# Projection on a weight column: from VectorE passes to TensorE products

## What was changed

The weight column is loaded with channels on the partitions. TensorE transposes each normalized column into two PSUM banks; after each group of four, ScalarE copies both banks to a double-buffered tile `now_t` and takes the sum over the nodes along with the copy, and TensorE multiplies the copied tile, as weights, with the weight column. The mean comes from the seven partial sums. VectorE copies the finished `h` from PSUM. Sixteen matmuls on zeros run ahead of the loop.

```diff
@@ -437,8 +439,8 @@
             hi_lines = [e.sb(f"hi_line{i}", [128, GI * QW], BF16) for i in range(2)]
             with ExitStack() as products:
                 f = Memory(nc, products, "gcn_")
-                prod = f.sb("prod", [P, 2, D])
                 now = f.sb("now", [P, 2, D])
+                now_t = f.sb("now_t", [128, 2, K, 4 * P])
             hi_lines.append(e.sb("hi_line2", [128, GI * QW], BF16))
             with ExitStack() as early:
                 f = Memory(nc, early, "gcn_")
...
@@ -470,7 +472,8 @@
 
             @block.sync
             def _(sp):
-                sp.dma_start(gcn_w[:], io["L0_gnn_gcn_w"].rearrange("d o -> o d").broadcast_to([P, D])).then_inc(gcn_in, 16)
+                for k in range(K):
+                    sp.dma_start(gcn_w[:, k:k + 1], io["L0_gnn_gcn_w"][k * 128:(k + 1) * 128, :]).then_inc(gcn_in, 16)
                 sp.dma_start(gcn_b[:], io["L0_gnn_gcn_b"].unsqueeze(0).broadcast_to([P, 1])).then_inc(gcn_in, 16)
                 sp.dma_start(w1[:], io["L0_gnn_w1"].rearrange("(k p) r -> p k r", p=128)).then_inc(gate_in, 16)
                 sp.dma_start(w2[:], io["L0_gnn_w2"]).then_inc(gate_in, 16)
...
@@ -534,10 +537,16 @@
                         act.wait_ge(now_used, j - 1)
                     act.activation(now[:, j % 2, :], c.x[:, j, :], ACT.Identity, bias=shift[:, j:j + 1],
                                    scale=small[:, 1, j:j + 1]).then_inc(now_ready, 1)
-                act.wait_ge(mean_sum, 1)
-                act.activation(mean_row[:], ps_gate[0:1, 0:D], ACT.Identity, scale=1.0 / N).then_inc(mean_row_ready, 1)
-                act.wait_ge(mean_turned, 1)
-                act.copy(mean[:], ps_gate[:, D:D + K]).then_inc(mean_ready, 1)
+                    if j + 1 in GROUP_ENDS:
+                        g = GROUP_ENDS.index(j + 1)
+                        act.wait_ge(now_used, j + 1)
+                        for k in range(K):
+                            act.activation(now_t[:, g % 2, k, 0:(j % 4 + 1) * P], looked[2 + k][:, 0:(j % 4 + 1) * P], ACT.Identity,
+                                           accum_out=group_sum[:, k, g:g + 1]).then_inc(now_t_ready, 1)
+                act.wait_ge(now_t_ready, K * len(NODE_GROUPS))
+                for k in range(K):
+                    ins = act.activation(group_sum_n[:, k, :], group_sum[:, k, :], ACT.Identity, scale=1.0 / N, accum_out=mean[:, k:k + 1])
+                ins.then_inc(mean_ready, 1)
                 act.wait_ge(var_ready, 2)
                 act.activation(std[:, 1, :], deg[:], ACT.Sqrt).then_inc(std_ready, 1)
                 act.wait_ge(table_out, 48)
...
@@ -578,12 +587,30 @@
                         ins = pe.transpose(bank[:, k * 128:(k + 1) * 128], rows[:, k, :], c.ident[:])
                 ins.then_inc(src_turned, 1)
 
+                keep_warm(pe, c, looked[0], 16)
+
+                def product_h(g):
+                    pe.wait_ge(now_t_ready, K * (g + 1))
+                    for j in range(*NODE_GROUPS[g]):
+                        for k in range(K):
+                            pe.matmul(parts[0][0:P, IG + j:IG + j + 1], now_t[:, g % 2, k, j % 4 * P:(j % 4 + 1) * P], gcn_w[:, k:k + 1],
+                                      start=(k == 0), stop=(k == K - 1))
+
                 for j in range(J):
                     pe.wait_ge(now_ready, j + 1)
-                    ins = pe.matmul(ps_gate[0:1, 0:D], c.ones[0:P, 0:1], now[:, j % 2, :], start=(j == 0), stop=(j == J - 1))
+                    if j % 4 == 0 and j:
+                        pe.wait_ge(now_t_ready, K * (j // 4))
+                    for k in range(K):
+                        ins = pe.transpose(looked[2 + k][:, j % 4 * P:(j % 4 + 1) * P], now[:, j % 2, k * 128:(k + 1) * 128], c.ident[0:P, 0:P])
                     ins.then_inc(now_used, 1)
-                pe.wait_ge(now_used, J)
-                pe.sem_inc(mean_sum, 1)
+                    if j + 1 in GROUP_ENDS:
+                        g = GROUP_ENDS.index(j + 1)
+                        if g == 1:
+                            pe.wait_ge(gcn_in, 48)
+                            pe.wait_ge(hot_ready, 1)
+                        if g:
+                            product_h(g - 1)
+                product_h(len(NODE_GROUPS) - 1)
 
                 for i in range(BI):
                     pe.wait_ge(hot_ready, i + 1)
...
@@ -591,10 +618,6 @@
                         ins = pe.matmul(parts[0][:, g:g + 1], hot[:, g, :], ones_b[:], start=True, stop=True)
                 ins.then_inc(counted, 1)
 
-                pe.wait_ge(mean_row_ready, 1)
-                for k in range(K):
-                    ins = pe.matmul(ps_gate[:, D + k:D + k + 1], mean_row[:, k * 128:(k + 1) * 128], c.ones[0:1, 0:1], start=True, stop=True)
-                ins.then_inc(mean_turned, 1)
                 pe.wait_ge(mean_ready, 1)
                 pe.wait_ge(gate_in, 64)
                 for k in range(K):
...
@@ -725,6 +748,8 @@
                 link(v.tensor_copy(lo2[:], twice(parts[2][:, 0:IG])))
                 v.wait_ge(counted, 1)
                 v.tensor_copy(per_item[:, 0:IG], parts[0][:, 0:IG]).then_inc(per_item_ready, 1)
+                link(v.tensor_copy(h[:], parts[0][0:P, IG:IG + J]))
+                v.sem_inc(h_done, 1)
                 v.wait_ge(dst_line_out, 16)
                 v.wait_ge(hi_out, 16)
                 link(v.tensor_tensor(halves(lo_hot[:]), by_two(lo2[:], IG, J2), row_two(IG, J2), ALU.is_equal))
...
@@ -746,16 +771,7 @@
 
                 to_nodes(1)
                 v.tensor_scalar(deg[:], node_sum[:], 1.0, None, ALU.add).then_inc(var_ready, 1)
-                v.wait_ge(gcn_in, 32)
-                for j in range(J):
-                    if j >= 2:
-                        v.wait_ge(chain, link.n + j - 1)
-                    v.scalar_tensor_tensor(prod[:, j % 2, :], c.x[:, j, :], small[:, 0, j:j + 1], gcn_w[:],
-                                           ALU.subtract, ALU.mult, accum_out=h[:, j:j + 1]).then_inc(chain, 1)
-                link.loop_end(J)
-                v.wait_ge(chain, link.n)
-                link(v.tensor_tensor(h[:], h[:], small[:, 1, :], ALU.mult))
-                v.sem_inc(h_done, 1)
+                v.wait_ge(gcn_in, 48)
                 compare(0)
                 compare(1)
                 v.wait_ge(hidden_sum, 1)
```

More of the change, by code:

```diff
@@ L78 @@
 NODE_GROUPS = tuple((j, min(j + 4, J)) for j in range(0, J, 4))
+GROUP_ENDS = tuple(j1 for _, j1 in NODE_GROUPS)
 class Link:
@@ L381, in block_gcn @@
         std = m.sb("std", [P, 2, J])
-        gcn_w = m.sb("gcn_w", [P, D])
+        gcn_w = m.sb("gcn_w", [128, K])
         gcn_b = m.sb("gcn_b", [P, 1])
@@ L395, in block_gcn @@
         b2 = m.sb("b2", [1, D])
-        mean_row = m.sb("mean_row", [1, D])
+        group_sum = m.sb("group_sum", [128, K, len(NODE_GROUPS)])
+        group_sum_n = m.sb("group_sum_n", [128, K, len(NODE_GROUPS)])
         mean = m.sb("mean", [128, K])
@@ L421, in block_gcn @@
         var_ready, std_ready, shift_ready = m.sem("var_ready"), m.sem("std_ready"), m.sem("shift_ready")
-        now_ready, now_used, mean_sum, mean_row_ready = (m.sem(n) for n in ("now_ready", "now_used", "mean_sum", "mean_row_ready"))
-        mean_turned, mean_ready = m.sem("mean_turned"), m.sem("mean_ready")
+        now_ready, now_used, mean_ready = (m.sem(n) for n in ("now_ready", "now_used", "mean_ready"))
         hidden_sum, hidden_ready = m.sem("hidden_sum"), m.sem("hidden_ready")
@@ L427, in block_gcn @@
             m.sem(n) for n in ("hot_ready", "counted", "per_item_ready", "item_rows_turned", "item_rows_ready", "nodes_summed"))
+        now_t_ready = m.sem("now_t_ready")
         hot_t_ready, looked_up, looked_free = m.sem("hot_t_ready"), m.sem("looked_up"), m.sem("looked_free")
```

## The computation

```python
x = _layernorm(x)                                   # 3125 x 256
chn_mean = x.mean(0)                                # all nodes are one graph
gate = sigmoid(relu(chn_mean @ w1 + b1) @ w2 + b2)
h = x @ gcn_w                                       # gcn_w is 256 x 1
deg = segment_sum(ones, dst) + 1
dis = rsqrt(deg)
spa = sigmoid(segment_sum(h[src] * dis[src] * dis[dst], dst) + gcn_b)   # with self loops
out = x * spa + x + x * gate
```

## The kernel as it stood

| | before |
|---|---|
| three runs, us | 1757.36, 1759.27, 1770.12 (median 1759.27) |
| profiled execution, time beside span, us | 1753.48, 1751.7 |
| busy over the span: PE, PEld, DVE, ACT, POOL, us | 1217.0, 876.9, 1240.8, 345.7, 907.9 |
| mean granted TensorE clock, whole span | 0.82 |
| granted clock, 39 to 56 us / 56 to 70 us / 70 to 120 us | 1.00 / 0.60 / 0.50 |
| DVE busy, 39 to 56 / 56 to 70 / 70 to 81 / 81 to 91 us | 17.00 / 14.00 / 8.70 / 9.81 |
| ACT busy in the same stretches, us | 12.85 / 0.24 / 0.39 / 0.00 |

### Profiler output for the unedited kernel

The page is one execution under the profiler, slowest core; times in us unless marked ns, Lnnn a source line. Parts: engine busy times, 40 slices in busy tenths (PEclk is TensorE's granted clock), DMA queues, the critical chain, the costliest instruction groups (busy, mean ns, idle before and its releaser), DMA issues. The chain is left out here.

```text
span 1751.7 us, 28975 instructions
## 1 busy us (share of the span) xinstructions
PE 1217.0 (69%) x8186; PEld 876.9 (50%) x8187; DVE 1240.8 (71%) x2861; ACT 345.7 (20%) x800; POOL 907.9 (52%) x914
## 2 busy tenths in 40 slices
PE   1676658888876699991724777666666645899990
PEld 0365634444432599990613333344433324799990
DVE  6988578898887677775456888766666677444444
ACT  1203400000000244440300111110111102344440
POOL 2000177777771366660067777777777710455540
PEclk9655679999998799995755988877677767899995
DMA  5062022322140244446379443434343426122228
GB/s 138 2 217 84 19 38 37 75 62 37 32 134 2 64 135 137 131 131 162 130 251 330 119 107 107 107 106 107 107 107 107 107 73 248 55 69 72 69 64 227
DMA packets 81835, 188.49 MB, mean 108 GB/s; under 512 B 20798, under 2 KB 38852, under 8 KB 81084
## 3 DMA queue, kind: packets, MB, share of 16 engines
q0 software_dynamic: 38960, 86.81, 19.1%
q1 hardware_dynamic: 42784, 100.68, 18.4%
HBM read 156.44 MB, written 31.39 MB: 107 GB/s over the span
## 5 line engine op out<-in xcount | busy, mean ns | idle before, releaser
L1757 POOL DMA_INDIRECT windows_ring<-z_table,tables_src_i x415 | 399.9, 964 | 176.5 <-issue 124.2
L1781 PE MATMUL windows_part<-windows_ring,windows_prob 128*125 128x257 f32 x830 | 318.2, 519 | 157.1 <-DVE windows_acc L1874 141.5
L1781 PEld LDWEIGHTS windows_part<-windows_ring,windows_prob 128*125 128x125 f32 x830 | 184.1, 249 | 290.9 <-issue 263.5
L987 POOL DMA_INDIRECT gat_edges_ring<-h_table,gcn_ids_src_i x256 | 243.5, 951 | 82.3 <-issue 77.8
L1018 PE MATMUL gat_edges_ps_sum<-gat_edges_payload,gat_edges_hi_hot 128*125 128x500 f32 x512 | 236.3, 617 | 59.9 <-DVE gat_edges_payload L1101 59.9
L1419 PEld LDWEIGHTS L_ffn_ps_h<-L_ffn_xs_t,L_ffn_w_now 128*128 128x128 f32 x1728 | 210.4, 194 | 17.1 <-DVE L_ffn_w_now L1484 6.2
L1419 PE MATMUL L_ffn_ps_h<-L_ffn_xs_t,L_ffn_w_now 128*128 128x128 f32 x1728 | 214.8, 278 | 5.6 <-DVE L_ffn_xs_t L1489 3.7
L1380 POOL DMA_INDIRECT L_ffn_xs<-x_rows,L_ffn_from_i x108 | 121.5, 1125 | 167.2 <-DVE L_ffn_to_i L1232 134.9
L1429 PE MATMUL L_ffn_ps_y<-L_ffn_w_all,L_ffn_hidden_s 128*128 x864 | 204.0, 379 | 0.0
L1391 POOL DMA_INDIRECT y_rows<-L_ffn_y,L_ffn_to_i x108 | 127.2, 1177 | 144.5 <-DVE L_ffn_y L1501 144.5
L1874 DVE TENSOR_TENSOR windows_acc<-windows_part,windows_acc 125x257 f32 x415 | 176.8, 426 | 21.7 <-issue 6.3
(11 more groups left out here) (401 smaller groups left out, 1414.7 us busy)
## 6 DMA issues: line engine op xcount, KB each, us to landing
windows_dst_line<-dst_line_dram SPq DMA_DIRECT2D x24, 576.0 KB
gcn_hi_line<-hi_line_dram SPq DMA_DIRECT2D x26, 512.0 KB
L_ffn_attr<-in_edge_attr_dram SPq DMA_DIRECT2D x50, 250.0 KB
L_ffn_w_all<-in_L_ffn_W_dram SPq DMA_DIRECT2D x24, 512.0 KB, 9.7
gat_edges_hi_line<-hi_line_dram SPq DMA_DIRECT2D x32, 250.0 KB
windows_ring<-z_table,tables_src_i POOLq DMA_INDIRECT x415, 2.8
L_ffn_y_back<-y_rows SPq DMA_DIRECT2D x10, 560.0 KB
gat_edges_ring<-h_table,gcn_ids_src_i POOLq DMA_INDIRECT x256, 2.4
```

The lines of the kernel that those rows point to most:

```text
L987: pool.indirect_dma_start(ring[:, slot, u, :], None, c.h_table, at).then_inc(gathered[slot], 16)
L1757: pool.indirect_dma_start(ring[:, s, u, :], None, c.z_table, at).then_inc(gathered[s], 16)
L1781: ins = pe.matmul(part[bank][:, 0:D + 1], prob[:, half, u, :], ring[:, s, u, 0:D + 1], start=True, stop=True)
```

## Measured

Run time went up by 0.55%.

The changed kernel takes 1766.76 us (median of 20 runs, 1758.19 to 1776.96) against 1757.85 us for the kernel before (20 runs, 1750.78 to 1770.12). The ratio is 1.0055 with a 95% interval of 1.0039 to 1.0070: 9 to 10 us slower. The profiled execution took 1767.71 us with a span of 1765.9 us.

What follows compares the result with a forecast made beforehand. VectorE was taken to carry the stage, waiting for counts queued on TensorE behind the projection. Wait grows 11 to 24 us against 10.3 saved, so plus 1 to plus 13; plus 4 taken: 1763 us, range 1752 to 1776.

Steps and rivals of the forecast that it cites:

- What VectorE saves: On VectorE before its first lookup comparison: the 25 projection passes go, 10.5 us off the path, less one small copy of 0.2 us.
- That the counts stand behind the projection and become the wait: On TensorE's queue: the projection precedes the 416 count matmuls; the count ends at 81 or 94 us, wait grows 11 to 24.
- The sizes: Projection loop and count: warm-up 4 us, ScalarE's part 4 to 4.5 us a group, about 6 at half clock, count 11.7.
- TensorE stays busy in front of the count, so full clock is likelier.: TensorE clock in the group loop: full clock ends the groups at about 70 us, half at 82; plus 4 us taken.
- two branches: End of the group loop: about 70 us at full clock or 82 at half; kernel about plus 1 to plus 13 us.
- The likeliest time, 4 us more: Whole kernel: plus 4 us, 1763 us, taken with full clock held likelier; within 1% given 0.90.

## Afterwards

### Why the prediction was right on the queue and wrong on the clock

**The cause.** The change took 25 passes of VectorE off the path, 10.6 us, and in return put a stretch of 41 us of warm-up and projection (38.9 to 80.0 us) into TensorE's queue, where 17 us of sums for the mean had stood, ahead of 416 count matmuls that VectorE waits for. Those counts used to be hidden behind VectorE's own comparisons: they began at 55.9 us and were done when VectorE needed them. Now they begin 11 us after the last comparison, and VectorE idles 21.2 us. The counts are copied 21.5 us later for 10.6 us saved; the difference, 11 us in the trace, accounts for the slowdown of 0.55%. With the same work in another order, the counts issued inside the loop and its tiles in other memory, the idle time fell to 5.5 us and the kernel took 1.0021 of the time before (1.0010 to 1.0032). With the products left out it took 1.0007 (0.9980 to 1.0033). The loss does not arise in later stages: the shift of 11.3 us at the first lookup comparison is still 10.8 us at the first product of the next large stage, `gat_edges_ps_sum` (240.5 before, 251.3 after).

**What VectorE saves: right.** The forecast was 10.5 us less a copy; the trace has 10.6 us and a copy of 0.17.

**That the counts stand behind the projection and become the wait: right.** It was forecast as 11 to 24 us more waiting; the copy of the counts moved by 21.5 us, from 70.19 to 91.71. One reading beside it was off: the forecast had VectorE wait for the counts before as well. In that trace VectorE makes two casts from 68.53 to 70.15 us and then copies the counts without idle time. The sum does not rest on it.

**The sizes: mostly right.** The forecast took 0.22 us for a weight pass at half clock and half of that at full. Sixteen passes took 3.36 us, 0.21 each, at the half clock, and 1.85 us, 0.12 each, in the one stretch at full clock. A group at half clock was forecast as about 6 us and took 5.54. A group paced by ScalarE alone was forecast as 4 to 4.5 us; with the products left out it took 4.39. The count, forecast as 11.7 us, took 11.4. The warm-up was forecast as 4 us and took 5.4.

**The step that failed: "TensorE stays busy in front of the count, so full clock is likelier."** TensorE did stay busy, 23.17 of the 24 us up to the count and 11.44 of the 11.5 us of the count, and the granted clock was 0.50 in both stretches. It had fallen between 49 and 50 us, with only transposes on the engine since the matmuls on zeros ended at 44.5, and all 50 products and the whole count ran at that level. In the kernel before, the clock was at 1.00 under the sums for the mean, which the change takes out, and it fell to 0.50 at 58.7 us, amid 368 count matmuls issued back to back. Why it did not rise again, no run shows. The forecast had two branches, 1 us more than before at full clock and 13 us more at half, with the end of the count at 94 us; the half clock came, the count ended at 91.5, and the trace shows 11. The likeliest time, 4 us more, leaned to the branch that did not come; the medians lie 8.9 us apart. That the measured 1766.76 us is close to the forecast of 1763 is in part luck, as a number between two branches is near either.

The Trainium skill, "TensorE: Matmul & The Clock Gate", Part 4 (PE-mode transpose), says that the full clock does not engage for transposes. This trace agrees as far as it goes: with transposes alone on the engine the granted clock fell from 1.00 to 0.50.

**Was the half clock the cause?** This was not separated. In the one group seen at full clock sixteen passes took 1.85 us instead of 3.36. With no products at all the kernel took 1.0007 of the time before (0.9980 to 1.0033), because 4.4 us a group of ScalarE's passes, copies and hand-overs, and then the count, were still in front. The count costs nearly the same at either level: in the kernel before its weight loads start 25.0 ns apart while the clock is still at 1.00 and 26.7 ns apart at 0.50, which is 0.7 us over 416. So the half clock acts on the products and transposes. By an estimate from the sixteen passes, it made the 100 passes 9.4 us longer, about what leaving the products out won back (8.6 us); full clock would then come to about break-even, the share of the transposes aside. Four matmuls on zeros in each group did not hold the clock, and the kernel took 1.0079 (1.0049 to 1.0108). A loop that runs at full clock from end to end was not seen in any run, so how much of the loss the half clock made stays open.

**How the 21.5 us divide.** Products 8.6 us (counts copied at 83.14 without them), warm-up 4.2 us (at 87.52 without it); the other 8.7 us is the remainder, transposes, copies and hand-overs, and it supposes that the two parts add up, which was not run.

**To the end.** The first comparison moved by 11.3 us, the medians by 8.9. The profiled execution of before was 4.4 us faster than its median and that of after 1.0 us slower, which makes the traces differ by more than the medians; no run separates what else may take up a share.

### What to carry to other kernels

Work moved from a loaded engine to a less loaded one is not free when that engine's queue holds, behind it, something the loaded engine waits for. Before moving it, find what its new neighbours in that queue are waited for, and put the awaited ones first: the same matmuls in another order were worth 0.34% here (1.0021 of the time before against 1.0055), though not enough to make the move pay. A product with one output column pays for a whole weight load: at the half clock 50 of them, two loads each, cost 21.7 us of weight loads for 25 columns of output.

### What the runs showed of the hardware

The granted clock that the profile lists could not be trusted ahead of its first change in these traces. With the sixteen matmuls on zeros ahead of the loop left out it reads 1.00 from 39 to 150 us, yet sixteen passes of products take 3.36 us there, just as at 0.50 in the changed kernel, and not 1.85 as at full clock. In the kernel before, the clock is listed as 1.00 at 32 us and as 0.50 at 71 us, yet four transpose passes of 128 columns take 1.11 us and 1.09 us there. Right behind the warm-up of the changed kernel four passes of 125 columns take 0.59 us. The sums for the mean show when the clock of the kernel before really rose: the listing has 1.00 throughout, but eight of their passes take 3.21 us from 38.90 us on, and four take 1.08 us from 42.31 us on. Rows of the timeline before:

```profile
32.46 1.11 PE L573 MATMUL gcn_parts<-ident,gcn_dst_rows 128*128 128x128 f32 x4 [14.89 <-DVE gcn_dst_rows L701]
...
38.90 3.21 PE L583 MATMUL gcn_ps_gate<-gcn_now,ones 125*1 125x256 f32 x8
...
42.31 1.08 PE L583 MATMUL gcn_ps_gate<-gcn_now,ones 125*1 125x256 f32 x4 [0.20 <-ACT gcn_now L535]
...
71.33 1.09 PE L607 MATMUL gcn_looked<-ident,gcn_per_item 128*128 128x128 f32 x4
```

One pass of these sums takes 0.63 us at 39 to 41 us and 0.38 us from 42.3 to 55.1. By these durations the kernel before ran at the lower of the two levels (1.2 GHz) up to about 41.5 us and at the higher (2.4 GHz) from there until the listed fall at 58.7, so the 1.00 listed for 39 to 56 us describes all but the first part of it. The durations tell the level. These are weight loads of the warm-up in the changed kernel:

```profile
42.50 0.15 PEld L232 LDWEIGHTS gcn_looked<-zeros_b 128*128 128x128 bf16 x1 [0.28 <-issue]
42.85 1.18 PEld L232 LDWEIGHTS gcn_looked<-zeros_b 128*128 128x128 bf16 x6 [0.20 <-issue]
```

The matmuls on zeros begin 0.43 us apart, and the weights of the last six are loaded within 1.18 us, 0.2 us apart: the clock rose during the warm-up, at about 42.8 us, though the listing has 1.00 on both sides.

The Trainium skill, "TensorE: Matmul & The Clock Gate", Part 1 (The HAM clock gate), says that the throttled state is the default and that activity releases it. The durations agree in part: without the warm-up the products took 3.36 us, at the lower level, and the clock rose during the sixteen matmuls on zeros. It did not rise again from 56 to 91.5 us, although TensorE was listed as busy nearly all that time.

A warm-up can cost more than it gives back: without its 5.4 us the counts were copied 4.2 us earlier, so it gave back 1.2. The clock that it raised had fallen again before the first product.
